# FP4's first group mixed and its blocks 0 to 3 decoded from unit 84 on, in the place of MX chunks 0 and 1

**Profiler page.** How to read it: one execution, slowest core, us unless ns; L and a number is a source line. 1 busy time by engine, 2 the same in 40 slices (tenths; PEclk the granted TensorE clock), 3 DMA queues, 4 the chain that set the end, 5 groups by cost and what they waited for, 6 DMA issues and landing times.

```text
span 2183.6 us, 27274 instructions
## 1 busy us (share of the span) xinstructions
PE 2066.7 (95%) x9270; PEld 1666.1 (76%) x9270; DVE 1563.5 (72%) x2891; ACT 709.7 (33%) x1247; POOL 750.4 (34%) x807
## 2 busy tenths in 40 slices
PE   3898879999999999999999999977999999999997
PEld 2676658888888888888888888765788888888886
DVE  5888768878888887665555445896876876877854
ACT  4767623333333333221112112223333233233232
POOL 5777635555545554332222222442210110110100
PEclk9999999999999999999999999988999999999999
DMA  3445321222222222233211113523010010010100
GB/s 138 151 164 174 126 78 64 82 84 82 83 78 82 83 83 78 92 123 119 82 58 59 58 59 112 174 88 106 10 49 28 22 49 20 30 48 0 39 20 20
DMA packets 96838, 168.76 MB, mean 77 GB/s; under 512 B 9268, under 2 KB 21684, under 8 KB 96709
## 3 DMA queue, kind: packets, MB, share of 16 engines
q1 hardware_dynamic: 96708, 167.14, 21.8%
HBM read 112.54 MB, written 54.56 MB: 77 GB/s over the span
## 4 chain that ended last, share of the span: by engine, by line
PE 79%; DVE 6%; DMA 1%; ACT 1%; issue 1%; SPq 0%; POOL 0%; DVEq 0%; POOLq 0%; ACTq 0%
PE pUp L113 28%; PE pY L113 20%; PE pGate L113 15%; PE pGate L1781 5%; PE pHT L113 3%; PE pHT L952 2%; PE pXT L1781 2%; PE pXT L952 1%; PE pOut L113 1%; DVE ln_stats L1491 0%; DVE x_quantised L1189 0%; DVE z_group L1515 0%; PE pXT L1833 0%; DMA xT_lo<-x_quantisedT_lo 0%; DVE fp_values L1483 0%
## 5 line engine op out<-in xcount | busy, mean ns | idle before, releaser
L847 POOL TENSOR_TENSOR h_quantised<-h_quantised,h_rounders 128x512 f32<-128x512 f32 x128 | 149.4, 1167 | 561.5 <-DVE h_quantised L841 561.5
L1159 DVE TENSOR_TENSOR pUp<-h_quantised,pUp 128x512 f32<-128x512 f32 x128 | 88.6, 692 | 261.9 <-ACT h_quantised L1044 261.9
L113 PE MATMUL pY<-mx_w_hi,hT_hi 128*128 128x512 f32 x512 | 215.2, 420 | 3.8 <-DVE x_quantised L1189 3.8
L113 PE MATMUL pGate<-mx_w_hi,xT_hi 128*128 128x512 f32 x512 | 208.2, 407 | 4.7 <-DVE x_quantised L841 2.9
L113 PE MATMUL pY<-mx_w_hi,hT_lo 128*128 128x512 f32 x512 | 204.1, 399 | 0.0
L113 PE MATMUL pY<-mx_w_lo,hT_hi 128*128 128x512 f32 x512 | 203.6, 398 | 0.0
L113 PE MATMUL pGate<-mx_w_hi,xT_lo 128*128 128x512 f32 x512 | 203.3, 397 | 0.0
L113 PE MATMUL pGate<-mx_w_lo,xT_hi 128*128 128x512 f32 x512 | 202.9, 396 | 0.0
L113 PE MATMUL pUp<-mx_w_hi,xT_hi 128*128 128x512 f32 x512 | 202.2, 395 | 0.0
L113 PE MATMUL pUp<-mx_w_lo,xT_hi 128*128 128x512 f32 x512 | 202.2, 395 | 0.0
L113 PE MATMUL pUp<-mx_w_hi,xT_lo 128*128 128x512 f32 x512 | 201.9, 394 | 0.0
(11 more groups left out here) (243 smaller groups left out, 5144.8 us busy)
## 6 DMA issues: line engine op xcount, KB each, us to landing
w_tiles<-in_w_tiles SPq DMA_DIRECT2D x48, 256.0 KB, 3.0
xT_hi<-x_quantisedT_hi SPq DMA_DIRECT2D x48, 256.0 KB, 2.8
xT_lo<-x_quantisedT_lo SPq DMA_DIRECT2D x48, 256.0 KB, 3.3
x_quantised<-x_after_half_ffn SPq DMA_DIRECT2D x48, 256.0 KB, 2.4
x_tiles<-in_x SPq DMA_DIRECT2D x16, 512.0 KB, 3.8
ctx_tiles<-in_ctx SPq DMA_DIRECT2D x16, 512.0 KB, 6.0
ctx_transposed<-in_ctxT SPq DMA_DIRECT2D x16, 512.0 KB, 4.8
x_after_attention<-x_tiles SPq DMA_DIRECT2D x16, 512.0 KB, 3.0
```

The costliest lines, as they stand in the source:

```text
L113: mm = pe.matmul(out, stationary[a], moving[b], start=first and n == 0, stop=last and n == 2)
L847: pool.tensor_tensor(V_, V_, A_, ALU.subtract).then_inc(sub, 1)
L1159: dve.tensor_tensor(values, V[:, u % 2], values, ALU.mult).then_inc(h_ready, 1)
```

**Starting point.**

| what | before |
|---|---|
| median of 3 runs | 2184.78 us (2183.04 to 2192.62) |
| the profiled execution, its own time | 2185.4 us |
| its span | 2183.6 us |
| TensorE (PE) busy | 2066.7 us, 95% |
| VectorE (DVE) busy | 1563.5 us, 72% |
| ScalarE (ACT) busy | 709.7 us, 33% |
| GpSimd (POOL) busy | 750.4 us, 34% |
| granted TensorE clock, mean | 0.98 |
| the chain that ended last | PE 79%, DVE 6%, DMA 1%, ACT 1% |

**Reference program.**

```python
# MX FFN, inner size 2048: four chunks of 512
gate = _mx_linear(x2d, gate_w)
up = _mx_linear(x2d, up_w)
h = jax.nn.silu(gate) * up
out = _mx_linear(h, down_w)
...
# mixing
y = Z + summary
mu = jnp.mean(y, axis=-1, keepdims=True)
var = jnp.mean((y - mu) ** 2, axis=-1, keepdims=True)
return (y - mu) / jnp.sqrt(var + LN_EPS) * gamma + beta
...
# FP4 FFN, inner size 1408: eleven blocks of 128
w_gu = _dequant_fp4(gate_up_packed, gate_up_scales, GROUP_SIZE)
w_down = _dequant_fp4(down_packed, down_scales, GROUP_SIZE)
gate_up = jnp.einsum('bsh,oh->bso', x, w_gu)
h = jax.nn.silu(gate) * up
y = jnp.einsum('bsi,hi->bsh', h, w_down)
rms = jnp.sqrt(jnp.mean(y * y, axis=-1, keepdims=True) + EPS)
return y / rms
...
x = x + jnp.tanh(g_xattn[0]) * _L0_xattn_ref(_layernorm(x, axis=-1), ctx_2048, ctx_2048)
x = x + jnp.tanh(g_ffn[0]) * _L0_ffn_ref(_layernorm(x, axis=-1), ...)
x = x + jnp.tanh(g_xattn[1]) * _L1_xattn_ref(_layernorm(x, axis=-1), ctx_2048, ...)
x = x + jnp.tanh(g_ffn[1]) * _L1_ffn_ref(_layernorm(x, axis=-1), ...)
```

**Modification.** The visits of rows 0 to 511 to chunk 3 move from units 112 to 115 to units 88 to 91, between the first four and the last twelve two-chunk visits. The overlay is laid out anew: high parts of blocks 0 to 3, low parts of blocks 0 to 4, the first group's tiles and the buffers of decoding and mixing lie where chunks 0 and 1 were; blocks 4 to 7 where chunk 2 was; the rest where chunk 3 was. Blocks 0 to 3 are decoded in units 84 to 91, blocks 4 to 7 in units 119 to 126, and blocks 8 to 10 in FP4's first group. The first group is mixed in units 97 to 103, one step to a unit, and transposed in units 105 to 108.

```diff
     NT, DB, KB = T // P, D // P, 512 // P
     EARLY = NT // 2
     visits = [(t, (0, 1)) for t in range(NT)]
-    visits += [(t, (2,)) for t in range(EARLY)] + [(t, (2, 3)) for t in range(EARLY, NT)] + [(t, (3,)) for t in range(EARLY)]
+    FIRST_GROUP = 4
+    visits += [(t, (2,)) for t in range(EARLY)] + [(t, (2, 3)) for t in range(EARLY, EARLY + FIRST_GROUP)]
+    visits += [(t, (3,)) for t in range(FIRST_GROUP)]
+    visits += [(t, (2, 3)) for t in range(EARLY + FIRST_GROUP, NT)] + [(t, (3,)) for t in range(FIRST_GROUP, EARLY)]
     NV = len(visits)
     units = [(v, c) for v, (_, chunks) in enumerate(visits) for c in chunks]
...
         last_c2 = max(u for u, (_, c) in enumerate(units) if c == 2)
 
+        last_c1 = max(u for u, (_, c) in enumerate(units) if c < 2)
+
+        def c0_free(eng):
+            eng.wait_ge(down_done, last_c1 + 1)
+
         def c2_free(eng):
             eng.wait_ge(down_done, last_c2 + 1)
...
     x_out = out.rearrange("b (t p) d -> (b t) p d", p=P).rearrange("(g t) p d -> g p t d", t=GT)
 
     def block_hi(b):
-        return (w_hi_first, b * BLOCK_COLS) if b < OWN_HI else (w_hi_last, (b - OWN_HI) * BLOCK_COLS)
+        part = 0 if b < IN_C0 else 1 if b < IN_C2 else 2
+        return w_his[part], (b - (0, IN_C0, IN_C2)[part]) * BLOCK_COLS
+
+    def block_lo(b):
+        return (w_los[0], b * 2 * CH) if b < LO_IN_C0 else (w_los[1], (b - LO_IN_C0) * 2 * CH)
 
     def gate_w(part, g, b, up):
-        if part:
-            at = b * 2 * CH + g * P
-            return w_lo_all[:, at:at + P]
-        w, at = block_hi(b)
-        at += (up * DB + g) * P
+        w, at = block_lo(b) if part else block_hi(b)
+        at += g * P if part else (up * DB + g) * P
         return w[:, at:at + P]
 
     def down_w(part, b):
-        if part:
-            return w_lo_all[:, b * 2 * CH + CH:(b + 1) * 2 * CH]
-        w, at = block_hi(b)
-        return w[:, at + BLOCK_COLS - D:at + BLOCK_COLS]
+        w, at = block_lo(b) if part else block_hi(b)
+        at += CH if part else BLOCK_COLS - D
+        return w[:, at:at + D]
+
+    def chunk_lo(j):
+        w, at = block_lo(j // 2)
+        at += j % 2 * CH
+        return w[:, at:at + CH]
...
-    DECODE, MIX, TURN = 117, 122, 127
+    MIX, TURN = 97, 105
+    DECODE = [84 + 2 * b if b < IN_C0 else 119 + 2 * (b - IN_C0) for b in range(AHEAD)]
 
     def decoded_at(u):
 
-        b, half = divmod(u - DECODE, 2)
-        if not 0 <= b < AHEAD:
-            return ()
-        return (b * BCH + 2,) if half else (b * BCH, b * BCH + 1)
+        for b in range(AHEAD):
+            if u == DECODE[b]:
+                return b * BCH, b * BCH + 1
+            if u == DECODE[b] + 1:
+                return (b * BCH + 2,)
+        return ()
...
         def early(u):
-            if u == DECODE - 1:
-                c2_free(sp)
+            if u == DECODE[0] - 1:
+                c0_free(sp)
                 load_words(0)
                 sp.dma_start(shift[:], io["nibble_shift"]).then_inc(shift_loaded, 16)
                 load_scales(1)
                 load_scales(2)
-                sp.dma_start(gate_s16[:], io["fp4_gate_scales"]).then_inc(gate_s_loaded, 16)
+                sp.dma_start(gate_s16[:, 0:FB * DB], io["fp4_gate_scales"]).then_inc(gate_s_loaded, 16)
                 load_words(1)
                 sp.dma_start(gamma[:], io["gamma"].rearrange("(a n) -> a n", a=1).to_broadcast([P, D])).then_inc(consts_loaded, 16)
                 sp.dma_start(beta[:], io["beta"].rearrange("(a n) -> a n", a=1).to_broadcast([P, D])).then_inc(consts_loaded, 16)
@@ -1424,7 +1440,7 @@
             if u == MIX - 1:
                 first_group_stored(sp)
                 load(0, 0)
-            if u > DECODE:
+            if u > DECODE[0]:
                 for i in decoded_at(u + 1):
                     load_scales(i)
                     if i % BCH == 0 and i // BCH + 1 <= AHEAD:
@@ -1474,7 +1490,7 @@
...
         def early(u):
             for i in decoded_at(u):
                 weights(i)
-            if u == DECODE + 1:
+            if u == MIX - 1:
                 mix_3(0, 0)
-            if u == MIX:
-                mix_1(0, 0)
-            if u == MIX + 1:
-                mix_2(0, 0)
-                mix_4(0, 0)
-            if u == MIX + 2:
-                mix_6(0, 0)
-            if u == MIX + 3:
-                mix_7(0, 0)
-                mix_8(0, 0)
-            if u == MIX + 4:
-                mix_9(0, 0)
+            for k, step in enumerate((mix_1, mix_2, mix_4, mix_6, mix_7, mix_8, mix_9)):
+                if u == MIX + k:
+                    step(0, 0)
             if TURN <= u < TURN + GT:
...
                 rstd_1(0, 0)
             if u == MIX + 1:
                 shift_x(0, 0)
+            if u == MIX + 2:
                 rstd_2(0, 0)
-            if u == MIX + 3:
+            if u == MIX + 5:
                 rstd_3(0, 0)
...
         def w_hi(i):
             b = i // BCH
-            if i == OWN_HI * BCH:
+            if i == IN_C2 * BCH:
                 all_down(act)
...
         def early(u):
-            if u == DECODE:
+            if u == DECODE[0]:
+                c0_free(act)
+            if u == DECODE[IN_C0]:
                 c2_free(act)
             for i in decoded_at(u):
                 w_hi(i)
...
             overlay = {name: w.sbuf(name, shape, dtype, side="right") for name, shape, dtype in (
-                ("fp4_w_hi", [P, 8 * 1536], F32R),
-                ("fp4_w_lo", [P, 11 * 1024], F32R), ("gamma_bc", [P, D], F32), ("beta_bc", [P, D], F32),
-                ("x_group1", [P, 4, D], F32), ("x3T_hi1", [P, 4, 512], F32R), ("x3T_lo1", [P, 4, 512], F32R),
+                ("fp4_w_hi0", [P, 4 * 1536], F32R),
                 ("x_group0", [P, 4, D], F32), ("x3T_hi0", [P, 4, 512], F32R), ("z_group", [P, 4, D], F32),
-                ("fp4_w_hi_last", [P, 3 * 1536], F32R), ("h3", [P, 2, 512], F32), ("spare", [P, 512], F32),
+                ("fp4_w_lo0", [P, 5 * 1024], F32R), ("gamma_bc", [P, D], F32), ("beta_bc", [P, D], F32),
                 ("x3T_lo0", [P, 4, 512], F32R), ("fp4_bytes", [P, 2, 384], I32), ("fp4_magnitudes", [P, 384], I32),
                 ("fp4_scales_bc", [P, 2, 512], F16), ("fp4_values", [P, 2, 512], F32), ("summary_bc", [P, 2, D], F32),
-                ("gate_scales", [P, 44], F32), ("gate_scales_f16", [P, 44], F16), ("spare2", [P, 318], F32))}
+                ("gate_scales", [P, 48], F32), ("gate_scales_f16", [P, 48], F16), ("spare", [P, 312], F32),
+                ("x_group1", [P, 4, D], F32), ("x3T_hi1", [P, 4, 512], F32R), ("x3T_lo1", [P, 4, 512], F32R),
+                ("fp4_w_hi1", [P, 4 * 1536], F32R),
+                ("fp4_w_hi2", [P, 3 * 1536], F32R), ("h3", [P, 2, 512], F32), ("spare2", [P, 512], F32),
+                ("fp4_w_lo1", [P, 6 * 1024], F32R))}
```

More of the change, by code:

```diff
@@ L801, in sums_free @@
             eng.wait_ge(y_added, NV)
-        fp4 = fp4_ffn(nc, io, shared, m, place, overlay, c2_free, all_down, first_group_stored, all_stored, banks_free, sums_free, out)
+        fp4 = fp4_ffn(nc, io, shared, m, place, overlay, c0_free, c2_free, all_down, first_group_stored, all_stored, banks_free, sums_free, out)
         block = ctx.enter_context(nc.Block())
@@ L1251, in _, with fp4_ffn @@
             fp4_rest()
-def fp4_ffn(nc, io, shared, m, place, overlay, c2_free, all_down, first_group_stored, all_stored, banks_free, sums_free, out):
+def fp4_ffn(nc, io, shared, m, place, overlay, c0_free, c2_free, all_down, first_group_stored, all_stored, banks_free, sums_free, out):
     B = shared["summary"].shape[0]
@@ L1275, in fp4_ffn @@
     BCH = BLOCK_COLS // CH
-    AHEAD = 6
-    OWN_HI = 8
+    AHEAD = 8
+    IN_C0, IN_C2, LO_IN_C0 = 4, 8, 5
     EXP5_UP = 2.0 ** 14
-    w_hi_first, w_lo_all, w_hi_last = overlay["fp4_w_hi"], overlay["fp4_w_lo"], overlay["fp4_w_hi_last"]
+    w_his, w_los = [overlay[f"fp4_w_hi{i}"] for i in range(3)], [overlay[f"fp4_w_lo{i}"] for i in range(2)]
     X = [overlay[f"x_group{i}"][:] for i in range(U)]
@@ L1476, in weights @@
                     dve.wait_ge(gate_s_loaded, 16)
-                    dve.tensor_copy(gate_s[:], gate_s16[:]).then_inc(gate_s_ready, 1)
+                    dve.tensor_copy(gate_s[:, 0:FB * DB], gate_s16[:, 0:FB * DB]).then_inc(gate_s_ready, 1)
                 return
@@ L1664, in w_lo @@
             wait_item(pool, whi_ready, j)
-            pool.tensor_tensor(w_lo_all[:, j * CH:(j + 1) * CH], value[:, j % 2], chunk_hi(i).bitcast(F32),
+            pool.tensor_tensor(chunk_lo(j), value[:, j % 2], chunk_hi(i).bitcast(F32),
                                ALU.subtract).then_inc(wlo_ready, 1)
```

**Predicted.** The prediction took TensorE to bound the kernel around the change, with VectorE failing to keep up where mixing and decoding share units. Net gain 16 - 2 - 1 + 1 = 14 us, giving 2171 us, range 2163 to 2181.

**Outcome.** Faster: a run takes 0.8% less time than it did.

The changed kernel takes 2168.12 us (median of 6 runs, 2164.22 to 2173.97) against 2185.78 us for the kernel before (6 runs): 0.992 of it, with a 95% interval of 0.9899 to 0.9941, so it is faster by 17.7 us or 0.8%. The profiled execution took 2167.86 us, its span is 2166.1 us.

What follows compares the result with a forecast made beforehand.

Steps and rivals of the forecast that it cites:

- The excess of 16 us in these units and at the last product: Units 121 to 127 and the last hidden product: all 16.2 us of excess over PE's 8.8 us per unit goes.
- the decoding and x_part ahead of the last product: Last hidden product: starts without decoding and x_part ahead of it, some 3 us of the 16.2 us excess.
- Decoding alone fits under a unit: MX units 84 to 91 and 119 to 126: decoding without mixing is covered while PE stays busy, 30.00 us of 30.
- One mixing step per unit: Units 97 to 103, no decoding there: each needs about 8 to 9.5 us against PE's 8.8; small overruns cost 1 us.
- The first group's transposes: Middle of MX: they take PE time there instead of filling gaps at its end, a loss of about 2 us.
- Two blocks fewer in FP4's first group: First FP4 group: two fewer blocks decoded there may give 1 us.
- PE's wait at the start of FP4: First FP4 group: decoding still waits 6.56 us for scales requested after the last MX rows are stored; PE stands behind it.
- The strongest way to end slower: Fifteen to nineteen middle units: PE stalls 1 to 1.5 us each plus half clock, over 20 us, near 2192; slower 0.06.

**Why the prediction was right, and which of its terms were off.**

The main cause of the gain: in units 122 to 126 VectorE had to decode blocks, mix the first group and quantise h, more than fits into the 8.8 us that PE needs for a unit. PE then waited twice for the transposed h, 2.79 and 4.31 us, and ran at half clock behind both waits (granted clock 0.50 from 1430 to 1435 us and from 1455 to 1459 us). The change moves the mixing to units in which nothing is decoded. Measured by VectorE's product of SiLU and up, one in each unit: from unit 121's to unit 127's it took 69.22 us before and 52.25 after, 17.0 us less, where the whole kernel gained 17.7 net of smaller gains and losses elsewhere. With the mixing and its transposes alone put back at the end the six units took 66.60 us and the kernel 2180.69 us, 12.6 more than the changed one (12.7 by the traces). So the mixing's place is worth some six to seven tenths of the gain; the rest comes from no longer decoding right ahead of the last product (2.6 us) and from the smaller share of decoding left to FP4's first group (2.2 to 3.4 us).

Point by point:

- **The excess of 16 us in these units and at the last product would go.** It did: 17.0 us. Of it 14.4 us belong to the mixing (66.60 us with the mixing put back against 52.25). The other 2.6 us belong to the decoding: the kernel with the mixing put back no longer decodes in units 127 and 128, and its products of units 126 and 127 are 7.56 us apart, where they were 10.14 before. The forecast had put 3 us on the decoding and x_part ahead of the last product, close to that. What had to be read from the rows was the difference between 69.2 us and six times PE's own 8.8; the two waits for the turned h alone, 2.79 and 4.31 us, would have given less than half, as they leave out the half clock and the later start of the last product.
- **Decoding alone fits under a unit, so blocks 0 to 3 cost nothing early.** Right: PE was busy 80.00 of the 80 us (1070 to 1150) in which they are decoded.
- **One mixing step per unit, at 8 to 9.5 us of VectorE work, would fit, with 1 us lost to overruns.** The mechanism was right, and the term was mis-sized: it was nothing. Units 83 to 116 took 1.83 us longer, and 1.73 of that is there only when the transposes are moved early. With the steps doubled up in five of these early units 1.9 us are lost, so the spread is worth that much there. Spread over seven units at the end, on top of the decoding, the mixing still cost 10.1 us by the traces: it is VectorE's room in the units that counts, and not so much how the steps are cut. How much of that room comes from the missing decoding and how much from the fewer additions to the rows in the early units (0.74 us in every second unit and not in each) was not separated.
- **The first group's transposes would cost 2 us in the middle, which they had not cost at the end.** Right: 1.73 us in units 104 to 116, and the drain (from unit 127's product to FP4's first gate matmul) takes 18.60 us with them and 18.59 without them, at the same granted clock of 1.00. They had filled time in which PE waited anyway.
- **Two blocks fewer in FP4's first group would give 1 us.** Mis-sized: it is 2.2 to 3.4. FP4's stage takes 689.05 us with eight blocks decoded ahead of it, 691.3 in the changed kernel with only six decoded ahead (a gap of 2.30 us without a cause in the trace taken off) and 692.49 before. In the first trace of the changed kernel a like gap of 2.07 us hid it.
- **What would stay: PE's wait at the start of FP4.** Right, and for the reason named. It was 9.2 us before and 10.0 and 9.6 us after. With the two rows of scales asked for before the last stores it fell to 1.5 and 1.2 us, and the kernel to 2159.85 us.
- **The strongest way to end slower**, stalls of 1 to 1.5 us in each of the middle units, did not occur: PE had no wait at all between product 83 and product 127 in the changed kernel.

The forecast was 14 us and the measured gain 17.7, or 17.5 between the traces. The difference of 3.5 is 1.0 more in units 121 to 127, 0.6 in units 116 to 121, overruns and transposes together 1.2 less than forecast, and 1.6 in the drain, which was not in the sum; the other way, 0.8 was lost before unit 83, where the kernels do the same. Part of the closeness is luck. The drain's 1.6 us can't be credited to the change, as the changed kernel's second trace has 20.16 us there, as much as before the change; and in the first trace the gap of 2.07 us in FP4 hid most of what the two blocks gave beyond the 1 us forecast. From the product of unit 83 to the end of the span the two traces of the changed kernel are 18.3 and 19.2 us shorter than the kernel before, and in a later set of runs the medians stood 21.0 us apart (2189.67 and 2168.66). So 14 us was on the low side, in the terms named above.

**What to carry to other kernels.**

When side work is folded under units that TensorE paces, add up the helper engine's time for each unit with everything that was put into it, and compare the sum with TensorE's own time for a unit; here units that took 15 us in place of 8.8 were paid for by TensorE, with a stretch at half clock on top. Price such a stretch by the distance between equal instructions of successive units and not by the sum of the listed waits. And look behind a moved bottleneck for requests queued behind stores: here two small loads that stood behind the last stores were worth 8 us, nearly half as much as the whole change.

**What the hardware showed that was not expected.**

**VectorE instructions took longer while GpSimd ran.** Between the products of units 98 and 99 the clamp of the rounders, 0.29 us in other units, took 1.68 us. VectorE's timeline of the changed kernel:

```profile
1200.76 0.69 DVE L1176 TENSOR_TENSOR hT_lo<-pHT,hT_hi 128x512 fp32r<-128x512 f32 x1
1201.37 1.68 DVE L847 TENSOR_SCALAR h_rounders<-h_rounders 128x512 bf16<-128x512 bf16 x1
1203.09 0.69 DVE L849 TENSOR_TENSOR h_quantised<-pUp,h_rounders 128x512 f32<-128x512 f32 x1
```

GpSimd's timeline of the same time, its addition of beta in the mixing:

```profile
1198.29 4.62 POOL L1651 TENSOR_TENSOR x_group<-x_group,beta_bc 128x2048 f32<-128x2048 f32 x1 [2.02 <-DVE z_group L1531]
```

The clamp ended at 1203.05, just behind GpSimd's instruction at 1202.91, while the instruction before it, which reads PSUM and one SBUF tile, kept its 0.69 us. In the same way the two integer steps of decoding take 0.89 and 1.09 us in MX units, where GpSimd quantises h, and 0.41 and 0.36 us in FP4's first group, where it does not:

```profile
1070.41 0.89 DVE L1477 TENSOR_SCALAR fp_bytes<-fp_bytes,nibble_shifts_sb 128x384 int32<-128x384 int32 x1
1071.34 1.09 DVE L1481 TENSOR_SCALAR fp_magnitudes<-fp_bytes 128x384 int32<-128x384 int32 x1
...
1479.69 0.41 DVE L1477 TENSOR_SCALAR fp_bytes<-fp_bytes,nibble_shifts_sb 128x384 int32<-128x384 int32 x1
1480.14 0.36 DVE L1481 TENSOR_SCALAR fp_magnitudes<-fp_bytes 128x384 int32<-128x384 int32 x1
```

GpSimd's two steps that turn h back from its quantised scale ran from 1069.92 to 1071.09 and from 1071.17 to 1072.22, and VectorE's two steps ended 0.21 us behind each. The Trainium skill, page "GPSIMD Engine Reference", section "1. Specifications", says that GpSimd shares its SBUF interfaces with VectorE, with contention for VectorE instructions in a 2-port mode or with two SBUF inputs. The VectorE instructions that took longer here stream one input, so by this rule they would have been in a 2-port mode; the trace does not show the mode. The link to the interface itself was argued from the times, and no run tested it.

**The same stall pattern does not always bring the half clock.** In the drain PE has the same four waits, 1.56, 0.96, 1.56 and 2.22 us, in both traces of the changed kernel (the second is the same kernel run again), yet the granted clock over it was 1.00 in one and 0.92 in the other, and the drain took 18.59 and 20.16 us. The Trainium skill, page "TensorE: Matmul & The Clock Gate", section "What's actually happening", calls the gate's timing free-running and so different from run to run; these two traces agree in that they differ; what made them differ is not in them.

**A gap in the instruction stream that comes and goes.** PE stood for 2.07 us with nothing to wait for at 1900 us in the first trace of the changed kernel, and for 2.30 us at the same instruction (at 1904 us) in the run with six blocks decoded ahead in place of eight. Its timeline in the changed kernel:

```profile
1895.06 0.63 PE L1843 MATMUL pXT<-identity,z_group 128*128 128x128 f32 x4 [0.63 <-DVE x3T_lo L1574]
1900.52 0.47 PE L1791 MATMUL pGate<-x3T_hi,fp_w_hi 128*128 128x512 f32 x1 [2.07 <-issue]
```

In exactly these two of the eight traces the profile counts 78 packets of the first instruction queue, and 69 in the six others, as in this row of the changed kernel's page:

```profile
q8 instruction: 78, 1.28, 0.3%
```

That fits a late fetch of instructions inside FP4's loop, but only the coincidence was seen.
